# Mode-power product of a ViT tower kernel: one float32 pass or three rounded passes

### What is the reference?

```python
h = _L0_tok_ref(L0_tok_A_abslog, L0_tok_A_phase, x, 1024)   # 2 Re( sum over n of C'[c,h,n] exp(dtA[h,n] t) )
h = jnp.concatenate([jnp.broadcast_to(cls_tok, ...), h], axis=1)      # (32, 65, 1024)
h = h + _L0_attn_ref(_layernorm(h), Wq, bq, Wk, bk, Wv, bv)            # softmax over heads at each token
h = h + _L0_ffn_ref(_layernorm(h), W, bias, A, Bf, coeffs, scales)     # x W^T + bias + sum_e w_e (x A_e) B_e
```

### Which lines change?

Both factors are split into a high part, rounded to float32r by ScalarE (`powers_hi`), and a low part, the rest, which GpSimd subtracts (`powers_lo`). TensorE adds up three float32r products, high x high, high x low and low x high, in place of one float32 product. The semaphores that said a factor may be overwritten follow its low part now. A smaller scratch for descriptors makes room for the four new tiles.

```diff
--- before.py
+++ after.py
@@ -508,6 +508,8 @@
         xr, xi = (xc[:, i, :].rearrange("p (r c) -> p r c", r=R) for i in range(2))
         pm, pt = sb("pm", [P, R, K, C]), sb("pt", [P, R, K, C])
         qm = sb("qm", [P, R, 8, 16])
+        pmh, pml = sb("pmh", [P, R, K, C], F32R), sb("pml", [P, R, K, C], F32R)
+        qmh, qml = sb("qmh", [P, R, 8, 16], F32R), sb("qml", [P, R, 8, 16], F32R)
         qt = pt[:, :, :, :].rearrange("p r k c -> p (r k c)")[:, 0:R * P].rearrange("p (r a b) -> p r a b", r=R, a=8)
         htok = [sb(f"htok{i}", [P, K, P]) for i in range(2)]
         E = sb("E", [P, L])
@@ -529,7 +531,7 @@
                  var1_ready rs1_ready qk_done qk_evac v_done vt_ready vb_ready qk_written qk_in
                  kb_ready qb_ready s_done sub_done exp_done et_ready o_done ot_ready ott_done otok_done
                  c_ready hi2_done lo2_done otok_read var2_ready h2b_ready f0_done f1_done y0_done y_ready
-                 y_out filled last_hi queries_split output_split output_split_pool dve_passed sp_passed dve_chain act_chain pool_chain""".split()
+                 y_out filled last_hi queries_split output_split output_split_pool pm_hi pm_lo q_hi q_lo dve_passed sp_passed dve_chain act_chain pool_chain""".split()
         s = {n: sem(n) for n in names}
         LAST = GROUPS - 1
         k_halves = [slice(0, K // 2), slice(K // 2, K)]
@@ -640,7 +642,7 @@
                 def powers_first(n):
 
                     if later(n, 2):
-                        pool.wait_ge(s["tok_done"], n - 1)
+                        pool.wait_ge(s["q_lo"], n - 1)
                     link(g.tensor_tensor(qm[:, :, :, :], big(n, T_AR), low(n, T_B1), ALU.mult))
 
                 def powers_second(n):
@@ -649,6 +651,12 @@
                     g.tensor_tensor(qm[:, :, :, :], qm[:, :, :, :], qt, ALU.add).then_inc(s["q_ready"], 1)
                     pool.wait_ge(s["q_ready"], n)
 
+                def powers_lo(n):
+                    pool.wait_ge(s["pm_hi"], n)
+                    g.tensor_tensor(pml[:, :, :, :], pm[:, :, :, :], pmh[:, :, :, :].bitcast(F32), ALU.subtract).then_inc(s["pm_lo"], 1)
+                    pool.wait_ge(s["q_hi"], n)
+                    g.tensor_tensor(qml[:, :, :, :], qm[:, :, :, :], qmh[:, :, :, :].bitcast(F32), ALU.subtract).then_inc(s["q_lo"], 1)
+
                 def scale_first(n):
 
                     pool.wait_ge(s["var1_ready"], n + 1)
@@ -674,6 +682,7 @@
                     powers_first(1)
                     scale_first(0)
                     powers_second(1)
+                    powers_lo(1)
                     term(2)
                     powers_first(2)
                     queries(0)
@@ -687,6 +696,7 @@
                     queries(1)
                     powers_second(2)
                     scale_second(0, 0)
+                    powers_lo(2)
 
                 def step(i, u):
                     attend, load, ahead = parts(i)
@@ -700,6 +710,8 @@
                         powers_second(i + 2)
                     if attend:
                         scale_second(i, u)
+                    if ahead:
+                        powers_lo(i + 2)
 
                 steps(pool, start, step, link, 2 * 3)
 
@@ -751,6 +763,14 @@
                             link(m)
                     m.then_inc(s["vb_ready"], 1)
 
+                def powers_hi(n):
+                    act.wait_ge(s["powers_ready"], n)
+                    if later(n, 2):
+                        act.wait_ge(s["tok_done"], n - 1)
+                    a_.activation(pmh[:, :, :, :], pm[:, :, :, :], ACT.Copy).then_inc(s["pm_hi"], 1)
+                    act.wait_ge(s["q_ready"], n)
+                    a_.activation(qmh[:, :, :, :], qm[:, :, :, :], ACT.Copy).then_inc(s["q_hi"], 1)
+
                 def exponential(n):
                     act.wait_ge(s["sub_done"], n + 1)
                     a_.activation(E[:, :], E[:, :], ACT.Exp, scale=float(D ** -0.5)).then_inc(s["exp_done"], 1)
@@ -767,6 +787,7 @@
 
                     a_.activation(fh[:, K - 1, :], stage[:, K - 1, :], ACT.Copy).then_inc(s["last_hi"], 1)
                     h_by_token(0, 0)
+                    powers_hi(1)
                     h_transposed(1, 1)
                     h_by_token(1, 1)
                     keys(0)
@@ -775,6 +796,7 @@
                     attended_hi(0, 0)
                     keys(1)
                     values(1)
+                    powers_hi(2)
 
                 def step(i, u):
                     attend, load, ahead = parts(i)
@@ -788,6 +810,8 @@
                     if load:
                         keys(i + 1)
                         values(i + 1)
+                    if ahead:
+                        powers_hi(i + 2)
 
                 steps(act, start, step, link, 2 * 6)
 
@@ -809,13 +833,14 @@
 
                 def h_transposed(n, scored):
 
-                    pe.wait_ge(s["powers_ready"], n)
-                    pe.wait_ge(s["q_ready"], n)
+                    pe.wait_ge(s["pm_lo"], n)
+                    pe.wait_ge(s["q_lo"], n)
                     if scored:
                         pe.wait_ge(s["sub_done"], n)
                     for r in range(R):
-                        m = mm(T[:, 256 * r:256 * r + 256], qm[:, r, :, :].rearrange("p a b -> p (a b)"),
-                               pm[:, r, :, :].rearrange("p k c -> p (k c)"), start=True, stop=True)
+                        for at, (a, b) in enumerate(((qmh, pmh), (qmh, pml), (qml, pmh))):
+                            m = mm(T[:, 256 * r:256 * r + 256], a[:, r, :, :].rearrange("p a b -> p (a b)"),
+                                   b[:, r, :, :].rearrange("p k c -> p (k c)"), start=(at == 0), stop=(at == 2))
                     m.then_inc(s["tok_done"], 1)
 
                 def h_by_token(n, w):
@@ -960,7 +985,7 @@
 
                     dve.wait_ge(s["x_in"], 32 * n)
                     if later(n, 2):
-                        dve.wait_ge(s["tok_done"], n - 1)
+                        dve.wait_ge(s["pm_lo"], n - 1)
                     tt(pm[:, :, :, :], xr.unsqueeze(2).to_broadcast([P, R, K, C]),
                        u1[:, bass.ds((n - 1) * R, R), :].unsqueeze(3).to_broadcast([P, R, K, C]), ALU.mult)
 
@@ -1140,7 +1165,7 @@
         "const": constants(),
         "maps": part_maps(),
     }
-    nc = bacc.Bacc("TRN2", target_bir_lowering=False, num_devices=1)
+    nc = bacc.Bacc("TRN2", target_bir_lowering=False, num_devices=1, dynamic_dma_scratch_size=1024)
     ins = [nc.dram_tensor(f"in_{n}", a.shape, mybir.dt.from_np(a.dtype), kind="ExternalInput").ap()
            for n, a in arrays.items()]
     y = nc.dram_tensor("out_rows", (C, H + 1, L), F32, kind="ExternalOutput").ap()
```

### What does the profiler show before the change?

How to read it: one execution, slowest core, us unless ns; L and a number is a source line. 1 busy time by engine, 2 the same in 40 slices (tenths; PEclk the granted TensorE clock), 3 DMA queues, 4 the chain that set the end, 5 groups by cost and what they waited for, 6 DMA issues and landing times.

```text
span 551.1 us, 9473 instructions
## 1 busy us (share of the span) xinstructions
PE 494.3 (90%) x3440; PEld 396.0 (72%) x3440; DVE 428.3 (78%) x520; ACT 203.7 (37%) x261; POOL 250.2 (45%) x172
## 2 busy tenths in 40 slices
PE   0805997969999999999999999999999999999976
PEld 0302555758888888888888888888888888888854
DVE  5999998887778786877787777878787868776771
ACT  1111444533252624344343525351625344343410
POOL 5838664675171726253453617170716253441301
PEclk9966997979999999999999999999999999999978
DMA  7924200210203031212121120213030212111111
GB/s 288 403 110 155 94 0 10 49 38 11 39 21 78 15 72 35 63 38 48 38 48 42 44 57 29 57 28 76 10 76 24 66 43 48 38 38 39 39 38 40
DMA packets 51669, 34.24 MB, mean 62 GB/s; under 512 B 37538, under 2 KB 46242, under 8 KB 51394
## 3 DMA queue, kind: packets, MB, share of 16 engines
q1 hardware_dynamic: 51648, 33.99, 22.5%
HBM read 21.00 MB, written 12.98 MB: 62 GB/s over the span
## 4 chain that ended last, share of the span: by engine, by line
PE 71%; DVE 10%; issue 1%; ACT 1%; DVEq 0%
PE F L802 35%; PE Q L802 21%; PE T L857 5%; PE T L817 5%; PE HT L826 3%; DVE qk L988 2%; DVE ot L1018 2%; PE F L880 1%; PE T L882 1%; DVE on L945 1%; DVE fl L1055 1%; DVE rden L1013 1%; DVE E L1046 1%; DVE hl L975 1%; PE F L869 1%
## 5 line engine op out<-in xcount | busy, mean ns | idle before, releaser
L802 PE MATMUL F<-fh,hh 128*128 128x512 f32 x272 | 112.8, 415 | 1.1 <-ACT hh L763 1.1
L802 PE MATMUL F<-fl,hh 128*128 128x512 f32 x272 | 109.1, 401 | 0.0
L662 POOL TENSOR_TENSOR QA<-qkc,cst 128x1024 f32<-128x1024 f32 x17 | 41.7, 2450 | 130.6 <-DMA qkc<-qk_scratch 130.6
L802 PE MATMUL Q<-wh,hh 128*128 128x256 f32 (+1 forms) x272 | 94.0, 364 | 0.0
L802 PE MATMUL Q<-wl,hh 128*128 128x256 f32 (+1 forms) x272 | 87.5, 340 | 0.0
L802 PE MATMUL F<-fh,hl 128*128 128x512 f32 x272 | 71.7, 406 | 0.0
L763 ACT ACTIVATE hh<-hw 128x512 fp32r<-128x512 f32 x34 | 21.5, 633 | 132.4 <-DVE hw L1027 130.9
L802 PEld LDWEIGHTS F<-fh,hh 128*128 128x128 f32 x272 | 52.5, 193 | 14.9 <-ACT hh L763 1.5
L802 PEld LDWEIGHTS F<-fl,hh 128*128 128x128 f32 x272 | 52.4, 193 | 11.1
L802 PEld LDWEIGHTS F<-fh,hl 128*128 128x128 f32 x272 | 51.2, 188 | 11.6
L802 PEld LDWEIGHTS Q<-wh,hh 128*128 128x128 f32 x272 | 51.9, 191 | 7.2 <-ACT hh L723 0.2
(11 more groups left out here) (142 smaller groups left out, 843.5 us busy)
## 6 DMA issues: line engine op xcount, KB each, us to landing
out_rows<-E SPq DMA_DIRECT2D x64, 128.0 KB
qk_scratch<-qk SPq DMA_DIRECT2D x17, 256.0 KB, 3.2
qkc<-qk_scratch SPq DMA_DIRECT2D x17, 256.0 KB, 2.7
stage<-in_wt SPq DMA_DIRECT2D x2, 2048.0 KB, 14.2
ring<-in_wq SPq DMA_DIRECT2D x8, 512.0 KB, 8.3
wsum<-in_wkv SPq DMA_DIRECT2D x1, 2048.0 KB, 21.5
xc<-in_x SPq DMA_DIRECT2D x32, 64.0 KB, 2.4
lora_a<-in_fa SPq DMA_DIRECT2D x1, 1024.0 KB, 5.1
```

Of the source, the lines that this page charges most:

```text
L662: g.tensor_tensor(QA[:, :, :, :], qkc[:, 0, :, :].unsqueeze(2).to_broadcast([P, B, R, D]), mask_q.unsqueeze(1).unsqueeze(3).to_broadcast([ ...
L802: return [lambda n=n, t=t, k=k, a=a: mm(dst, t[:, k, :], a[:, k, cols], start=(n == 0), stop=(n == 3 * K - 1)) for n, (t, k, a) in enumera ...
```

### What were the times without the change?

| | |
|---|---|
| time, median of 3 executions | 552.5 us (552.33 to 552.61) |
| span of the profiled execution | 551.1 us (its own time is not listed beside it) |
| TensorE matmul busy | 494.3 us, 90% |
| VectorE busy | 428.3 us, 78% |
| GpSimd busy | 250.2 us, 45% |
| ScalarE busy | 203.7 us, 37% |
| mean granted TensorE clock | 0.960 |

### What happened to the run time?

New time over old: 1.1335, so slower.

The changed kernel takes 626.73 us (median of 4, 625.28 to 627.92); the kernel before takes 552.41 us (552.22 to 552.61). The ratio is 1.1335, 95% interval 1.1317 to 1.1354: slower, on the side that was forecast, but 74.3 us slower where 52 were forecast, and outside the range.

The account below looks back on a forecast made before the run. TensorE sets the pace, with the loop closing through GpSimd. Per group +3.7, about 0.1 for the signal, -0.35 make +3.5 us; fourteen groups 49 us, the first two about 3: +52 us, 604.5 us, range 596 to 612.

Parts of the forecast that it names:

- The wait closes the loop: TensorE's product in each loop group waits for GpSimd's subtractions, low parts ready near 319.8: +3.7 us, not absorbed later.
- The rival that the subtractions hide in GpSimd's idle time: In GpSimd's list: only TensorE's saving counts, 16 times 0.35 us, giving 547 us; faster was given 0.02.
- The price of what follows the gap: TensorE's work after the wait: no term in the sum; idle gaps lowering the granted clock would make it more, unpriced.
- The saving of the rounded passes: TensorE's product: twelve rounded passes take about 1.4 us against 1.75 us for float32, saving 0.35 us per group.
- The first groups: The first two groups, beside fourteen loop groups: about 3 us lost together.

### Why was the prediction right in direction and wrong in size?

The main cause is the wait of TensorE for GpSimd's two subtractions: it leaves TensorE idle for 3.4 us in every group, and the idle time also lowers TensorE's granted clock afterwards. With the same roundings and subtractions still done, but not waited for (the low parts left out of the product), the kernel took 551.39 us where the changed one takes 626.73 us. The forecast was 604.5 us, with a range of 596 to 612.

- **The wait closes the loop: right.** The prediction had GpSimd's list end just when TensorE reaches the product, so that the subtractions at the end of that list would hold TensorE up by 3.7 us, with nothing to fill the gap. The trace shows 2.35 and 1.27 us for them (2.40 and 1.28 were taken from the nearest rows) and a gap of 3.4 us (322.72, when the pass that began at 322.49 has issued, to 326.16). The chain of work that ended last was 71% TensorE before; now it is 32% TensorE, 17% GpSimd and 13% the transfers through the scratch, so the loop does close through GpSimd. With the clock held up by filler matmuls a group takes 29.24 us against 25.95 before: 3.29 us more, where 3.5 were forecast. The rival that the subtractions hide in GpSimd's idle time fails by this. Doing the subtractions ahead of the bias add cuts the gap to 1.6 us and the time to 584.06 us.
- **The price of what follows the gap: this step failed.** The sum took the product and all that comes after it at full clock; a lower clock stood there only as "it is more", without a price, and the range left no room for it. The granted clock fell to 0.66 over the 5 us after each gap, a mix of the two levels 2.4 and 1.2 GHz, and the product and the eight passes behind it took 4.89 us where they take 3.38 with the gap filled. Over a group that is 30.69 - 29.24 = 1.45 us. With 14 filler matmuls in the gap, more work and the same wait, the kernel took 606.35 us: 20.4 us of the loss are the clock's. That 606.35 us lies 2 us from the forecast is partly luck, as the loop groups lost less than forecast (3.29 us) and the first ones more (6.8 us by the third, where 3 were forecast). The Trainium skill, in "TensorE: Matmul & The Clock Gate", section "HAM oscillation — how this bites in real kernels", describes a loop in which each wait for data throttles TensorE, so that the next tile's work starts at the low clock; this case's trace agrees that a wait in each group brings the low clock, with 1.00 over a loop group before and 0.94 over one now, but in the changed kernel the new work does not start at it: the clock was still 1.00 for the first 0.96 us from the product on (326.10 to 327.06) and 0.52 in the next 0.94 us.
- **The clock follows the gap, not the kind of product.** With the float32 product put back and the wait kept, the clock still fell (0.71 over 5.8 us) and the kernel took 634.73 us. With the subtractions moved ahead of the bias add, gaps of 1.6 us left it at 1.00.
- **The saving of the rounded passes: right in sign, too large.** Forecast were 0.35 us per group from the spacing of other rounded passes. The twelve passes took 1.50 us at full clock (347.67 to 349.17, with the filler) where 1.4 were estimated. With the subtractions not waited for, a group fell from 25.95 to 25.73 us, 0.22 us. Ahead of the loop some 2.6 us are lost once, so that this kernel ends only 0.2% under the kernel before.
- **The first groups: too low.** About 3 us were forecast for the first two together. By the starts of GpSimd's query operation 8.3 us are lost by the third group: the first one starts 5.7 us later (110.29 against 104.59), the next two intervals change by -1.0 and +3.6 us. Of the 5.7 us, 1.5 stood before any added work: an operation of the setup on GpSimd starts at 77.98 against 76.44, and over the traces of the kernels with the subtractions its start varies from 76.41 to 77.98. The first subtractions took 3.21 and 2.24 us there, and TensorE waited 3.98 us for them.

The account closes: 8.3 us by the third group, 5.4 and 4.5 us in the next two, 12 x 4.74 = 56.9 us in the last twelve, and -0.8 us at the end make 74.3 us, the difference of the two spans (625.4 - 551.1).

### What carries over to other kernels?

An engine with half its time idle can still have no slack where it matters: look at when its list ends and who waits for that end, and put new work that feeds the pacing engine ahead of work that can wait. When a change opens an idle gap on TensorE, price the work after the gap at a lower clock as well, here 1.45 us on top of a gap of 3.4 us; other matmuls in the gap gave it back, and gaps of 1.6 us did not cost it. A saving on the pacing engine of 0.2 us per group is not worth inputs that arrive 3.4 us late.

### What did the runs show of the hardware that was not expected?

In the changed kernel the clock did not fall in the gap. It was granted at 1.00 while TensorE idled (322.70 to 326.10) and for the first passes of the new work, and fell only in the middle of the product, with TensorE busy: the gap is paid for after it, in work that looks dense in the trace. Where the fall comes is not fixed. With the float32 product put back and the wait kept, eight of the last 14 groups were like that, and in the other six the clock fell before the gap was over: in one it was at 0.78 over the last 1.4 us of the gap and at 0.50 over the 5 us after it, and that group took 32.28 us where the mean was 31.27 us. In the loop a fall came with each gap of 3.4 us in these two kernels and with none of the gaps of 1.6 us with the subtractions moved ahead of the bias add.

GpSimd's subtractions took longer ahead of the loop, where VectorE was subtracting weights. Both timelines of the changed kernel, VectorE first (one subtraction, three in a row, and a later one), then GpSimd's two:

```profile
99.72 1.23 DVE L1080 TENSOR_TENSOR fl<-stage,fh 128x1024 fp32r<-128x1024 f32 x1
...
102.64 6.66 DVE L1080 TENSOR_TENSOR fl<-stage,fh 128x1024 fp32r<-128x1024 f32 x3
...
115.32 1.23 DVE L1080 TENSOR_TENSOR fl<-stage,fh 128x1024 fp32r<-128x1024 f32 x1
```

```profile
99.95 3.21 POOL L656 TENSOR_TENSOR pml<-pm,pmh 128x1024 fp32r<-128x1024 f32 x1
103.13 2.24 POOL L658 TENSOR_TENSOR qml<-qm,qmh 128x512 fp32r<-128x512 f32 x1
```

GpSimd's two take 3.21 and 2.24 us where they take 2.35 and 1.27 in the loop. VectorE's three, which begin while GpSimd's first is under way, take 2.22 us each on average. VectorE's one at 99.72, which begins ahead of GpSimd's first, takes 1.23 us, as does the one at 115.32, with none of these subtractions beside it. The Trainium skill, in "SBUF — State Buffer", states in section "Who interferes with whom" that a VectorE operation on two inputs in SBUF contends with a GpSimd operation that reads SBUF, and in section "Summary: rules for kernel authors" that the one which is issued second is held until the first is through. The pair at 99.72 and 99.95 agrees, as the second is the longer one by 0.86 us; for the operations after it these rows don't show which was held by which.
